# q and k stacked together by six transfers in place of twelve, with the repeated parts copied by ScalarE

**Profile.** One profiled execution on the slowest core, in us unless ns is written; L12 is line 12 of the kernel. 1 busy time (PEld: TensorE's weight loads), 2 busy tenths in 40 slices (PEclk: granted clock), 3 DMA queues, 4 the chain that ended last, 5 costly groups with the idle time before them and its releaser, 6 DMA issues.

```text
span 388.4 us, 6907 instructions; the slowest of 8 cores (386.8 to 388.4 us)
## 1 busy us (share of the span) xinstructions
PE 319.9 (82%) x2808; PEld 244.0 (63%) x2808; DVE 201.8 (52%) x565; ACT 160.8 (41%) x288; POOL 85.8 (22%) x127
## 2 busy tenths in 40 slices
PE   4849888764966798469999977799999999988894
PEld 3527657752643656238667767675868867975694
DVE  0444796347459624567792256729539530462043
ACT  1694121016201145647457610382541688127700
POOL 2838231346022034302110300090000100000000
PEclk9998896557889859769999999899999999999998
DMA  7100000007751000002500000340310000000000
GB/s 200 37 0 2 3 0 3 2 14 244 213 67 14 6 1 15 0 0 31 52 3 3 2 3 0 44 39 0 76 26 2 2 15 0 2 3 14 0 2 14
DMA packets 11099, 11.18 MB, mean 29 GB/s; under 512 B 892, under 2 KB 10300, under 8 KB 10812
## 3 DMA queue, kind: packets, MB, share of 16 engines
q1 hardware_dynamic: 11068, 10.74, 13.6%
HBM read 6.97 MB, written 0.52 MB: 19 GB/s over the span
## 4 chain that ended last, share of the span: by engine, by line
PE 56%; DVE 22%; ACT 13%; issue 3%; POOL 2%; DMA 2%; POOLq 0%; SPq 0%; ACTq 0%; DVEq 0%
PE ps L498 54%; ACT hx L1340 5%; DVE nmax_attn L1097 5%; DVE arena L976 1%; DMA k_proj<-in_k_proj 1%; ACT L1237 1%; DVE arena L1097 1%; DVE arena L975 1%; DVE arena L971 1%; DVE acc L1186 1%; POOL fc2s L1434 1%; POOL arena L1419 1%; DVE nh_attn L890 1%; PE ps L578 1%; DMA Qst_attn<-mT_attn 1%
## 5 line engine op out<-in xcount | busy, mean ns | idle before, releaser
L498 PE MATMUL ps<-arena 64*64 64x64 f32 (+11 forms) x890 | 59.0, 265 | 8.2 <-DVE arena L911 4.5
L1340 ACT ACTIVATE hx<-ps,fc1bs 128x256 f32<-128x256 f32 x128 | 53.2, 471 | 26.8 <-PE ps L498 26.1
L498 PE MATMUL ps<-fc2s,hx 128*128 128x128 f32 x512 | 62.2, 276 | 0.0
L498 PEld LDWEIGHTS ps<-fc2s,hx 128*128 128x128 f32 x512 | 59.8, 192 | 0.4
L498 PEld LDWEIGHTS ps<-arena 64*64 64x64 f32 (+5 forms) x890 | 41.9, 151 | 21.9 <-issue 13.4
L498 PE MATMUL ps<-nx2T_attn,fc1s 128*128 128x256 f32 x192 | 49.3, 400 | 2.8 <-DVE acc L1186 2.0
L498 PEld LDWEIGHTS ps<-nx2T_attn,fc1s 128*128 128x128 f32 x192 | 34.8, 195 | 13.3 <-ACT hx L1340 5.4
L1186 DVE SCALAR_TENSOR_TENSOR acc<-ps,gatesm,acc 128x128 f32<-128x128 f32 x64 | 21.8, 347 | 35.2 <-PE ps L498 35.1
L498 PE MATMUL ps<-k_masks 128*128 128x256 bf16 (+1 forms) x96 | 30.8, 321 | 0.0
L1300 ACT ACTIVATE pT_attn<-ps 128x512 f32<-128x512 f32 x36 | 20.4, 597 | 16.7 <-PE ps L498 16.5
L1097 DVE TENSOR_REDUCE nmax_attn<-ps 128x2 f32<-128x512 f32 (+1 forms) x36 | 22.0, 680 | 6.7 <-PE ps L498 6.6
(11 more groups left out here) (312 smaller groups left out, 521.8 us busy)
## 6 DMA issues: line engine op xcount, KB each, us to landing
fc1s<-in_fc SPq DMA_DIRECT2D x1, 2048.0 KB, 8.2
fc2s<-in_fc SPq DMA_DIRECT2D x1, 2048.0 KB, 14.7
Qst_attn<-parts_attn SPq DMA_DIRECT2D x18, 64.0 KB
Kst_attn<-parts_attn SPq DMA_DIRECT2D x18, 64.0 KB
arena<-arena SPq DMA_DIRECT2D x12, 64.0 KB
k_gates<-in_k_gates SPq DMA_DIRECT2D x1, 517.0 KB, 5.6
out_dram<-xo SPq DMA_DIRECT2D x4, 128.0 KB, 1.8
arena<-in_x_T SPq DMA_DIRECT2D x3, 128.0 KB, 2.1
```

Source lines behind the costliest of these rows:

```text
L498: return nc.tensor.matmul(o, l, r, start=start, stop=stop, skip_group_check=onto)
L1340: last = X.activation(hx[:, e, f, :], bank[6 + (u + 1) % 2][:, k * N:(k + 1) * N], ACT.Gelu, bias=fc1bs[:, e * FC + f:e * FC + f + 1])
```

**Starting point.**

| what | value |
|---|---|
| time, median of 3 runs | 390.52 us (390.34 to 390.83) |
| profiled execution, time | 390.23 us |
| profiled execution, span of the slowest core | 388.4 us |
| spans of the 8 cores | 386.8 to 388.4 us |
| busy share: TensorE matmul, VectorE, ScalarE, GpSimd | 82%, 52%, 41%, 22% |
| transfers Qst from parts | 18, of 64 KB each (pass B3, in the arena, is counted apart) |
| transfers Kst from parts | 18, of 64 KB each |
| exponential of 128x512 on ScalarE (L1300) | 36 times, mean 597 ns |
| VectorE's second cast of pass B0 (L1080) | starts at 106.0 us, lasts 0.43 us |
| share of the chain that ended last, by engine | TensorE 56%, VectorE 22%, ScalarE 13%, DMA 2% |

**Computes.**

```python
# x is 32 x 256 x 128, float32
x = layernorm(x + gated_slot_attention(x))   # 8 heads, 64 slots
nx = layernorm(x, ln1_w, ln1_b)
q, k, v = split(nx @ Wqkv + bqkv, 3)         # 16 heads of 8
scores = q @ k.T / sqrt(8), causal
y = x + softmax(scores) @ v @ Wo + bo
y = y + moe(layernorm(y, ln2_w, ln2_b))      # 8 experts of 512, top 2, exact gelu
out = layernorm(x + y)
```

**Patch.** One tile QK holds both stacks, and the parts lie in a tile `rows` with the six pairs in order (in memory that the exponentials use later). VectorE writes each part to one row of q and one of k, ScalarE copies the repeated parts to the other rows in three copies, and six transfers each take one row of q and k together. Before, twelve transfers took each one row of q or of k. The residuals are computed in place, and VectorE waits for the last reading of the exponentials in place of the stacking of the pass before. The pairs have another order; KMAX remains 96. GpSimd's fills of the two stacks become one.

```diff
--- before.py
+++ after.py
@@ -51,7 +51,7 @@
 EPS = 1e-5
 PARTS = 3
 
-PAIRS = [(p, r) for p in range(PARTS) for r in range(PARTS - p)]
+PAIRS = [(0, 0), (1, 0), (0, 1), (1, 1), (2, 0), (0, 2)]
 KS = len(PAIRS) * HD
 KMAX = 96
 ONES2 = float(np.array([0x3F803F80], np.uint32).view(np.float32)[0])
@@ -239,14 +239,12 @@
 
             buf = allocator(f"attn{n}", room)
             S = Lane()
-            S.Qst = buf("Qst", [128, NH, N], BF16)
-            S.Kst = buf("Kst", [128, NH, N], BF16)
+            S.QK = buf("QK", [128, NH, 2, N], BF16)
             S.pT = buf("pT", [128, 2, 3, 512])
+            S.rows = S.pT[:, 0].rearrange("p w n -> p (w n)").bitcast(BF16).rearrange("p (r j n) -> p r j n", r=len(PAIRS), j=2)
             S.oT2 = buf("oT2", [128, G4, N])
             S.vaug = buf("vaug", [128, T, NH, 32])
-            S.parts = buf("parts", [128, PARTS, 2, N], BF16)
             S.qkf = buf("qkf", [128, 2, N])
-            S.resid = buf("resid", [128, 2, N])
             S.x1c = buf("x1c", [128, T, 128])
             S.nh = buf("nh", [128, T, 128])
             S.nxT = buf("nxT", [128, N])
@@ -458,20 +456,18 @@
                     sp.wait_ge(s_late_filled, N_ATTN_FILLED)
                 else:
                     sp.wait_ge(S.s_s2_ps, nth(attn_turn[b] - 1, 12, 12))
-                for part in range(PARTS):
-                    sp.wait_ge(S.s_parts_ready, nth(attn_turn[b], PARTS, part + 1))
-                    for row, (p, r) in enumerate(PAIRS):
-                        at = slice(row * HD, (row + 1) * HD)
-                        if p == part:
-                            sp.dma_start(S.Qst[at], S.parts[:, part, 0, :]).then_inc(S.s_q_stack, 16)
-                        if r == part:
-                            sp.dma_start(S.Kst[at], S.parts[:, part, 1, :]).then_inc(S.s_k_stack, 16)
+                for row, (p, r) in enumerate(PAIRS):
+                    sp.wait_ge(S.s_parts_ready, nth(attn_turn[b], PARTS, max(p, r) + 1))
+                    if 0 < row < 4:
+                        sp.wait_ge(S.s_dup_ready, nth(attn_turn[b], 3, row))
+                    sp.dma_start(S.QK[row * HD:(row + 1) * HD].rearrange("p h j n -> p h (j n)"),
+                                 S.rows[:, row].rearrange("p j n -> p (j n)")).then_inc(S.s_stack, 16)
 
             def mt(b):
 
                 S = attn[b]
                 sp.wait_ge(s_mt_ready, nth(b))
-                sp.dma_start(S.Qst[KMAX:KMAX + PARTS], S.mT[:]).then_inc(S.s_mx_stack, 16)
+                sp.dma_start(S.QK[KMAX:KMAX + PARTS, :, 0, :], S.mT[:]).then_inc(S.s_mx_stack, 16)
 
             def end1(m):
 
@@ -1072,15 +1067,15 @@
                 V.tensor_scalar(S.qkf[:, 1, :], S.bank[1][:, N:2 * N], b2qk[:, 1:2], None, ALU.add).then_inc(s_qkf_ready, 1)
                 dve.wait_ge(s_qkf_ready, nth(b))
                 if attn_before[b] is not None:
-                    dve.wait_ge(S.s_q_stack, STACKED * attn_turn[b])
-                    dve.wait_ge(S.s_k_stack, STACKED * attn_turn[b])
-                V.tensor_copy(S.parts[:, 0], S.qkf[:]).then_inc(S.s_parts_ready, 1)
-                dve.wait_ge(S.s_parts_ready, nth(attn_turn[b], PARTS, 1))
-                own(V.tensor_tensor(S.resid[:], S.qkf[:], S.parts[:, 0], ALU.subtract))
-                V.tensor_copy(S.parts[:, 1], S.resid[:]).then_inc(S.s_parts_ready, 1)
-                dve.wait_ge(S.s_parts_ready, nth(attn_turn[b], PARTS, 2))
-                own(V.tensor_tensor(S.resid[:], S.resid[:], S.parts[:, 1], ALU.subtract))
-                V.tensor_copy(S.parts[:, 2], S.resid[:]).then_inc(S.s_parts_ready, 1)
+                    dve.wait_ge(S.s_o2_ps, nth(attn_turn[b] - 1, G4, G4))
+
+
+                part = [S.rows[:, 0]] + [S.rows[:, k:k + 2].rearrange("p r j n -> p (r j) n")[:, 0:4:3, :] for k in (1, 4)]
+                V.tensor_copy(part[0], S.qkf[:]).then_inc(S.s_parts_ready, 1)
+                for p in (1, 2):
+                    dve.wait_ge(S.s_parts_ready, nth(attn_turn[b], PARTS, p))
+                    own(V.tensor_tensor(S.qkf[:], S.qkf[:], part[p - 1], ALU.subtract))
+                    V.tensor_copy(part[p], S.qkf[:]).then_inc(S.s_parts_ready, 1)
                 dve.wait_ge(s_pv_ps, nth(b))
                 V.tensor_tensor(S.vaug[:, :, :, 0:HD], S.bank[2][:, 0:N].rearrange("p (t h v) -> p t h v", t=T, h=NH),
                                 bvB[:].rearrange("p (h v) -> p h v", h=NH).unsqueeze(1).broadcast_to([128, T, NH, HD]),
@@ -1281,6 +1276,18 @@
                 act.wait_ge(s_nht_ps, nth(b))
                 X.activation(S.nxT[:], S.bank[0][:, 0:N], ACT.Identity, bias=ln1c[:, 1:2], scale=ln1c[:, 0:1])\
                     .then_inc(s_nxt_ready, 1)
+
+            def pqk(b):
+
+
+                S = attn[b]
+                act.wait_ge(S.s_parts_ready, nth(attn_turn[b], PARTS, 1))
+                for j, row in ((1, 1), (0, 2)):
+                    X.activation(S.rows[:, row:row + 4:3, j, :], S.rows[:, 0:1, j, :].broadcast_to([128, 2, N]), ACT.Copy)\
+                        .then_inc(S.s_dup_ready, 1)
+                act.wait_ge(S.s_parts_ready, nth(attn_turn[b], PARTS, 2))
+                X.activation(S.rows[:, 3], S.rows[:, 1:3].rearrange("p r j n -> p (r j) n")[:, 0:4:3, :], ACT.Copy)\
+                    .then_inc(S.s_dup_ready, 1)
 
             def mt(b):
 
@@ -1344,7 +1351,7 @@
             in_order({
                 ("A", "proj"): proj, ("A", "gf"): gf, ("A", "gp"): gp, ("A", "dv"): dv_, ("A", "yt"): yt,
                 ("A", "softmax"): softmax, ("A", "qet"): qet, ("A", "ot"): ot,
-                ("B", "nht"): nht, ("B", "mt"): mt, ("B", "s"): exps, ("B", "av"): av, ("B", "at"): at_, ("B", "nh2"): nh2,
+                ("B", "nht"): nht, ("B", "pqk"): pqk, ("B", "mt"): mt, ("B", "s"): exps, ("B", "av"): av, ("B", "at"): at_, ("B", "nh2"): nh2,
                 ("B", "lg"): lgs, ("M", "up"): up})
 
         @block.gpsimd
@@ -1370,8 +1377,9 @@
             def fill_attn(b, filled):
 
                 S = attn[b]
-                words = [x.rearrange("p h n -> p (h n)").bitcast(F32) for x in (S.Qst, S.Kst)]
-                fills = [(S.gates, 0.0), (S.mparts, 0.0), (words[0][0:KMAX], 0.0), (words[1][0:KMAX], 0.0), (words[1][KMAX:128], ONES2),
+                words = S.QK.rearrange("p h j n -> p (h j n)").bitcast(F32)
+                fills = [(S.gates, 0.0), (S.mparts, 0.0), (words[0:KMAX], 0.0),
+                         (words[KMAX:128].rearrange("p (h j n) -> p h j n", h=NH, j=2)[:, :, 1, :], ONES2),
                          (S.vaug, 0.0), (S.vaug[:, :, :, HD:HD + 1], 1.0)]
                 assert len(fills) == N_ATTN_FILLED
                 fill(fills, filled)
```

More of the change, by code:

```diff
@@ L275, in attn_lane @@
             S.bank = [ps[:, k, :] for k in range(first_bank, first_bank + 3)]
-            S.s_q_stack = sem(f"q_stack{n}")
-            S.s_k_stack = sem(f"k_stack{n}")
+            S.s_stack = sem(f"stack{n}")
+            S.s_dup_ready = sem(f"dup_ready{n}")
             S.s_mx_stack = sem(f"mx_stack{n}")
@@ L710, in sc @@
                 if u == 0:
-                    pe.wait_ge(S.s_q_stack, STACKED * (attn_turn[b] + 1))
-                    pe.wait_ge(S.s_k_stack, STACKED * (attn_turn[b] + 1))
+                    pe.wait_ge(S.s_stack, STACKED * (attn_turn[b] + 1))
                     pe.wait_ge(s_vaug_ready, nth(b))
@@ L718, in sc @@
                     for j in range(4):
-                        mm(tiles(o, j), S.Qst[0:KMAX, 4 * u + j, 0:128], S.Kst[0:KMAX, 4 * u + j, 0:128], j == 0, False)
+                        mm(tiles(o, j), S.QK[0:KMAX, 4 * u + j, 0, 0:128], S.QK[0:KMAX, 4 * u + j, 1, 0:128], j == 0, False)
                     last = mm(o, identb[:], negmask[:], False, True)
@@ L722, in sc @@
                     for j in range(2):
-                        mm(o[:, j * N:(j + 1) * N], S.Qst[0:KMAX, 2 * (u - 4) + j, 128:N], S.Kst[0:KMAX, 2 * (u - 4) + j, :],
+                        mm(o[:, j * N:(j + 1) * N], S.QK[0:KMAX, 2 * (u - 4) + j, 0, 128:N], S.QK[0:KMAX, 2 * (u - 4) + j, 1, :],
                            j == 0, False)
@@ L748, in scores @@
                     n = N if w < 2 else 128
-                    mm(o[:, j * n:(j + 1) * n], S.Kst[0:KMAX + PARTS, h, w // 2 * 128:w // 2 * 128 + 128], S.Qst[0:KMAX + PARTS, h, N - n:N], j == 0, False)
+                    mm(o[:, j * n:(j + 1) * n], S.QK[0:KMAX + PARTS, h, 1, w // 2 * 128:w // 2 * 128 + 128], S.QK[0:KMAX + PARTS, h, 0, N - n:N], j == 0, False)
                 if w < 2:
@@ L1474 @@
 N_GSA_FILLED = 5
-N_ATTN_FILLED = 7
+N_ATTN_FILLED = 6
 PACKS = {
```

**Effect.** New time over old: 1.0088, so slower.

| | before | after |
|---|---|---|
| time, median of 6 runs | 390.60 us (390.34 to 390.88) | 394.23 us (392.29 to 395.20) |
| ratio, with its 95% interval | | 1.0088 (1.0063 to 1.0114) |
| profiled execution, time | 390.23 us | 393.84 us |
| profiled execution, spans of the 8 cores | 386.8 to 388.4 us | 389.9 to 391.6 us |

The changed kernel is slower by 3.6 us.

A forecast was written before the change was run, and what follows sets the result against it. The prediction took the chain of waits behind ScalarE's added copies to bound the kernel: 1.0 + 0.3 + 1.8 = 3.1 us, less a little slack, so 390.5 + 2.9 = 393.4 us, range 391.3 to 395.2.

The forecast's parts named there:

- B0: In pass B0: the third copy delays the small exponential, on the chain with GpSimd's 2.87 us behind it, by 1.0 us.
- B1: In pass B1: the same exponential is held as long, but expert matmuls fill most of TensorE's time; 0.3 us charged.
- B2: In pass B2: ScalarE has no work due, so the copies cost nothing.
- B3: In pass B3: the copies stand before the last two gelu pairs, so TensorE's bias matmuls start 1.8 us later.
- Later slack: After the charged delays: slack may take back a little of the 3.1 us sum, leaving 2.9 us.
- What the change shortens is the stacking: Stacking of q and k: twelve transfers become six with doubled packets; TensorE's 1.10 us wait in B1 credited nothing.
- the forecast's rival: TensorE's score matmuls of B1 come 1.10 us earlier, B0 and B3 absorb the copies: 389.4 us; chance of faster 0.09.

**Why the prediction was right, and which of its steps missed.**

The forecast was 393.4 us, in a range of 391.3 to 395.2; measured were 394.2, against 390.6 before. The direction and the main cause stand: three copies in each pass that ScalarE runs ahead of critical work. With these copies alone added to the kernel before, and its transfers untouched, it took 393.8 to 395.3 us, a ratio of 1.011 (1.007 to 1.015), where the whole change has 1.009 (1.006 to 1.011). With the copies alone taken out of the changed kernel it took 389.7 to 390.8 us, beside 389.6 and 389.8 for the kernel before. The terms follow, each measured between the same two VectorE instructions on each core, median of the cores:

- B0 (first cast of q and k to the row maxima), forecast 1.0 us: measured 0.8. The copies hold the small exponential behind them, and GpSimd's work behind it starts at 107.11 instead of 106.32 us. With the copies taken out, or run behind the work that they had held up, the stretch took 18.5 and 18.6 us, against 19.3 with the change and 18.4 before. Of the 0.8 us, 0.55 come from GpSimd; where the rest arises was not taken apart.
- B1 (first cast to the softmax of the other attention, A3), forecast 0.3 us: measured 1.5. This step failed. It counted the copies' own length and left out the table load of 1.28 us ahead of the exponential. Before, the load ran early, from 176.87 us, in a wait that cost nothing; a copy in between holds it back until the copies are done, and then it is on the path. With one tiny exponential set ahead of the copies the stretch took 11.6 us, against 13.0 in the change and 11.5 before. The Trainium skill, page "ScalarE: Activation LUTs", section "What ACT_TABLE_LOAD costs", gives about 1283 ns for the load and 1380 ns more for a drain: the trace agrees with the first number and shows nothing of the second, for the exponential starts 1.29 us after the load does (181.69 to 182.98 us), so the measurement decides for 1.3 us.
- B2, forecast nothing: up to the last expert sum behind its copies both kernels take 57.8 us.
- B3 (the last gelus of M1 behind B3's copies), forecast 1.8 us: measured 1.6. The gelus begin 1.0 us after VectorE's second cast does (276.19 and 275.19 us) instead of 0.9 before it (273.42 and 274.29), and TensorE's bias matmuls wait 1.57 us for them.
- Later slack, forecast to take back 0.2 us: none. From M1's second expert sum to the end both kernels take 108.0 us.
- Not forecast: 1.0 us came back ahead of B2's maxima. Before, TensorE's clock fell to its lower level for 3.4 us at about 250 us on 7 of 8 cores (0.79 granted from 246 to 254 us); with the change it does so on none (1.00). And 0.4 us more were lost between B0 and B1, where the clock stays at its lower level until about 174 instead of 171 us. That the sum came out well is luck in part: the 1.2 us that B1 was short and the 1.0 us that the clock gave back nearly cancel, and the total is better than the steps. From B0's first cast to the end they make 3.2 us; the times differ by 3.6, and where the other 0.4 lie was not traced.
- "What the change shortens is the stacking": this premise was wrong. SyncE issues for 4.5 us instead of 7.9, but the burst of B1 lasts 12.2 us with 1536 packets of 512 bytes and 12.3 us with 768 of 1024; a packet takes 78 ns or 153. Nothing was credited for it, so the sum did not suffer. With the copies gone TensorE still waited 0.87 us for the stack in B1 (0.70 before); in the changed kernel that wait is gone only because TensorE comes later. So the forecast's rival, a faster kernel because this wait goes, had nothing to gain from.

Why two transfers in one take as long as the two was not taken apart by a run. Each fills 8 neighbouring partitions from 128. The Trainium skill, page "SBUF — State Buffer", section "Door 1: The DMA port swizzle", says that the rate depends on how many of 16 ports the partitions reach; by its map 8 aligned partitions reach 2 of them, which from its 436 GB/s gives an estimate of 54 GB/s. The traces show 64 to 66 GB/s in these bursts, a fifth above that estimate; the page's rule was not tested here.

It also matters that the copies cannot simply be moved. With B3's copies run behind the second exponential of B2, M1's stretch took 2.1 us again as before, but the stack landed later and TensorE waited 1.8 us for it before B3's scores, and the kernel took 395.1 to 395.8 us. With all copies placed where the engine seemed free it took 396.5 to 396.8 us: the first three losses were gone, but TensorE waited 2.74 us for B3's stack on the slowest core and then ran 7 us at its lower clock.

**What to carry to other kernels.**

When work is added to an engine that is idle half the time, look at the next instruction behind it in program order at each place, at what that one is waiting for, and at whether a table load rides ahead of it: the price is there and not in the engine's busy share. Before paying for fewer or larger transfers, compare the length of a burst from first packet to last with the time of its issues: if it is the longer one and the duration of a packet grows with its bytes, the merge has little to gain; here it gained nothing. And work that feeds a transfer has a second deadline, the start of the transfer, so moving it back in the order can bring in a new wait.

**What the runs showed of the hardware.**

- Packets of 512 bytes took 78 ns and of 1024 bytes 153 ns in transfers that fill 8 partitions of on-chip memory each; six pairs of rows, 768 KB in all, took 12.2 and 12.3 us, 64 GB/s in either form.
- The clock inside a stretch differed between kernels that do the same work there. The fall at about 250 us was there on 7 of 8 cores before, on none with the change or with the copies alone, and on 6 of 8 with the copies taken out. With all copies moved, a fall of 7 us came in on the slowest core after TensorE had idled 2.74 us in B3. The times of the changed kernel spread over 2.9 us where those of before spread over 0.5 beside them, and over 1.6 in a later session. What sets a fall was not isolated.
- A copy on ScalarE needed no table load (20 loads on every core with and without the twelve copies), but it stood between two functions and moved the load that followed.
